# Three levels of completeness for the expert tiles, mixed tiles four apart, and a wait at every eighth x scatter

### What is the reference?

```python
x = x + attn_a(layernorm(x)); x = x + ffn(layernorm(x))
x = x + attn_b(layernorm(x)); x = x + ffn(layernorm(x))

def ffn(xt):                       # E = 16 experts, INTER = 176, TOPK = 4
    scores = softmax(xt @ Wg.T)
    topi = top_k(scores within the 2 best of 4 groups, 4)
    combine = scores at topi, 0 elsewhere
    h = silu(einsum('td,eid->eti', xt, W1)) * einsum('td,eid->eti', xt, W3)
    y = einsum('etd,te->td', einsum('eti,edi->etd', h, W2), combine)
    z = silu(xt @ Ws1.T) * (xt @ Ws3.T) @ Ws2.T
    return y + z
```

### Which lines change?

Tiles are ordered by three levels: full with the first 8, 10 or 12 tiles of tokens, then the rest. The loads of tiles 0 to 15 wait for 32 scatters, of tiles 16 to 23 for 40, of tiles 24 to 31 for 48, and all after for 64. GpSimd issues 48 scatters ahead of the first result store instead of 52, and scatters 8, 16, 24, ... also wait for the landing of the scatter before them (so far each waited for the one before that only). The mixed tiles are 35, 39, ..., 63 instead of 29, 35, ..., 71. The accumulation of the results is as it was.

```diff
-MIX = tuple(range(29, NJ, 6))
+MIX = tuple(range(35, 64, 4))
...
-EARLY_T = 10
-EARLY = 24
-LATE_FIRST = 12
+LEVELS = (8, 10, 12)
+NL = len(LEVELS)
+FIRST_X = 48
...
-            for parity in range(2):
-                sp.wait_ge(sm(f"scat{parity}"), 16 * (EARLY_T * TOPK // 2 + past(f, NT * TOPK // 2)))
             for j in range(NJ):
...
-                if j == EARLY:
-                    for parity in range(2):
-                        sp.wait_ge(sm(f"scat{parity}"), 16 * (NT * TOPK // 2) * (1 + past(f, 1)))
+                for t, first in zip(LEVELS + (NT,), (0,) + tuple(TOPK * t - NE for t in LEVELS)):
+                    if j == first:
+                        for parity in range(2):
+                            sp.wait_ge(sm(f"scat{parity}"), 16 * (t * TOPK // 2 + past(f, NT * TOPK // 2)))
                 load(j)
...
                 if n >= 2:
                     pool.wait_ge(sm(f"scat{n % 2}"), 16 * (n // 2 + past(f, NT * TOPK // 2)))
+                if n > 0 and n % 8 == 0:
+                    pool.wait_ge(sm(f"scat{(n - 1) % 2}"), 16 * ((n + 1) // 2 + past(f, NT * TOPK // 2)))
...
-            for n in range(TH * TOPK, EARLY_T * TOPK + LATE_FIRST):
+            for n in range(TH * TOPK, FIRST_X):
                 scatter(n)
-            late = range(EARLY_T * TOPK + LATE_FIRST, NT * TOPK)
+            late = range(FIRST_X, NT * TOPK)
...
-                ch(dve.tensor_scalar(r[:, 5:6], r[:, 4:5], float(EARLY), lane_late, ALU.min, ALU.subtract))
-                ch(dve.tensor_scalar(r[:, 6:7], r[:, 4:5], float(EARLY), r[:, 3:4], ALU.is_lt, ALU.mult))
-                ch(dve.tensor_tensor(r[:, 7:8], r[:, 4:5], r[:, 5:6], ALU.add))
-                ch(dve.tensor_scalar(r[:, 7:8], r[:, 7:8], r[:, 6:7], r[:, 5:6], ALU.mult, ALU.subtract))
+                ch(dve.tensor_copy(lev_v[:, 0:1], lane))
+                ch(dve.tensor_copy(lev_v[:, 1:NL + 1], s_ps[:, 1, 0:NL]))
+                ch(dve.tensor_tensor(lev_d[:], s_ps[:, 1, NL:2 * NL], lev_v[:, 1:NL + 1], ALU.subtract))
+                ch(dve.tensor_tensor(lev_v[:, 0:NL], lev_v[:, 0:NL], lev_d[:], ALU.add))
+                ch(dve.tensor_tensor(lev_h[:], lev_f[:, 0:NL + 1], lev_f[:, 1:NL + 2], ALU.subtract))
+                ch(dve.tensor_tensor(lev_v[:], lev_v[:], lev_h[:], ALU.mult))
+                ch(dve.tensor_reduce(r[:, 7:8], lev_v[:], X, ALU.add))
...
-                pe.matmul(s_ps[:, 1, 0:1], upper, full[:], start=True, stop=True, skip_group_check=True)\
+                pe.matmul(s_ps[:, 1, 0:NL], upper, full[:], start=True, stop=False, skip_group_check=True)
+                pe.matmul(s_ps[:, 1, NL:2 * NL], ones, full[:], start=False, stop=True, skip_group_check=True)\
                     .then_inc(sm("e_scan"), 1)
```

More of the change, by code:

```diff
@@ L74 @@
 WR = 6
-EARLY_T = 10
-EARLY = 24
-LATE_FIRST = 12
+LEVELS = (8, 10, 12)
+NL = len(LEVELS)
+FIRST_X = 48
 assert (ROWS * TOPK + NE * (HALF - 1)) // HALF <= 2 * NJ <= 2 * P and NJ % XR == 0 and XR == 2 * B
 assert ROWS * TOPK // P <= PLAIN and NE <= 2 * MIXED and MIXED == len(MIX) <= XR
-assert all(j % 2 == 1 and j >= EARLY for j in MIX)
-assert EARLY * P <= EARLY_T * P * TOPK - NE * (P - 1)
+assert all(j % 2 == 1 and j >= TOPK * LEVELS[-1] - NE for j in MIX) and MIXED == len(range(MIX[0], MIX[-1] + 1, 4))
 SCH = [(0, 128), (128, 128), (256, 96)]
@@ L175, in build @@
         yt = xnT2[:, :, :, :].rearrange("p a c t -> p (a c t)").rearrange("p (q e) -> p q e", q=XR)
-        c_f = sb("c_f", [P, 128 + 16 + 256 + NP + 2 * MIXED + 16 + XR + NT + 6])
+        c_f = sb("c_f", [P, 128 + 16 + 256 + NP + 2 * MIXED + 16 + XR + NT + 5])
         c_b = sb("c_b", [P, 128 + 256 + 256 + 256], BF16)
@@ L217, in build @@
         pad_row = sb("pad_row", [P, NE], I32)
-        full = sb("full", [P, 1], BF16)
+        full = sb("full", [P, NL], BF16)
+        lev = sb("lev", [P, NL, NE])
+        lev_r = sb("lev_r", [P, NL])
+        lev_f = sb("lev_f", [P, NL + 2])
+        lev_d = sb("lev_d", [P, NL])
+        lev_v = sb("lev_v", [P, NL + 1])
+        lev_h = sb("lev_h", [P, NL + 1])
         place = sb("place", [P, 2, NP], BF16)
@@ L248, in build @@
         o += XR + NT
-        lane, lane_late, lane_unit = c_f[:, o:o + 1], c_f[:, o + 1:o + 2], c_f[:, o + 2:o + 3]
-        lane_slot = {"f": c_f[:, o + 3:o + 4], "h": c_f[:, o + 4:o + 5]}
-        lane_expert = c_f[:, o + 5:o + 6]
+        lane, lane_unit = c_f[:, o:o + 1], c_f[:, o + 1:o + 2]
+        lane_slot = {"f": c_f[:, o + 2:o + 3], "h": c_f[:, o + 3:o + 4]}
+        lane_expert = c_f[:, o + 4:o + 5]
         ident_b = c_b[:, 0:128]
@@ L1329, in full_tiles @@
                 total = s_ps[:, 0, NT * NE:(NT + 1) * NE]
-                early = s_ps[:, 0, (NT + 1) * NE:(NT + 2) * NE]
+                early = s_ps[:, 0, (NT + 1) * NE:(NT + 1 + NL) * NE].rearrange("p (l e) -> p l e", l=NL)
                 dve.scalar_tensor_tensor(pad_row[:], experts_i, float(REGION), total, ALU.mult, ALU.add)\
                     .then_inc(sm("e_pads"), 1)
-                ch(dve.tensor_scalar(a[:, 0, :], early, 0.5 - HALF, 1.0 / P, ALU.add, ALU.mult))
+                ch(dve.tensor_scalar(lev[:], early, 0.5 - HALF, 1.0 / P, ALU.add, ALU.mult))
                 ch(dve.tensor_scalar(nt[:, 0, :], total, HALF / 2 - 0.5, 1.0 / HALF, ALU.add, ALU.mult))
@@ L1347, in full_tiles @@
                 ch(dve.tensor_tensor(last, first, pairs, ALU.add))
-                rounded(a[:, 0, :])
-                ch(dve.tensor_tensor(a[:, 1, :], a[:, 0, :], first, ALU.add))
+                rounded(lev[:])
+                ch(dve.tensor_tensor(lev[:], lev[:], first.unsqueeze(1).to_broadcast([P, NL, NE]), ALU.add))
                 ch(dve.tensor_scalar(a[:, 2, :], last, lane, None, ALU.is_le))
-                ch(dve.tensor_scalar(a[:, 3, :], a[:, 1, :], lane, None, ALU.is_le))
-                ch(dve.tensor_reduce(r[:, 0:2], a[:, 2:4, :], X, ALU.add))
+                ch(dve.tensor_scalar(lev[:], lev[:], lane, None, ALU.is_le))
+                ch(dve.tensor_reduce(r[:, 0:1], a[:, 2, :], X, ALU.add))
+                ch(dve.tensor_reduce(lev_r[:], lev[:], X, ALU.add))
                 ch(dve.tensor_scalar(r[:, 2:3], r[:, 0:1], float(NE - 1), -float(NE), ALU.min, ALU.add))
-                ch(dve.tensor_tensor(r[:, 3:4], r[:, 2:3], r[:, 1:2], ALU.subtract))
-                ch(dve.tensor_scalar(r[:, 3:4], r[:, 3:4], 1.0 + NE, None, ALU.add))
-                dve.tensor_copy(full[:], r[:, 3:4]).then_inc(sm("e_full"), 1)
+                ch(dve.tensor_scalar(r[:, 3:4], r[:, 2:3], 1.0 + NE, None, ALU.add))
+                ch(dve.memset(lev_f[:, 0:1], 1.0))
+                ch(dve.memset(lev_f[:, NL + 1:NL + 2], 0.0))
+                ch(dve.tensor_scalar(lev_f[:, 1:NL + 1], lev_r[:], -1.0, r[:, 3:4], ALU.mult, ALU.add))
+                dve.tensor_copy(full[:], lev_f[:, 1:NL + 1]).then_inc(sm("e_full"), 1)
             def pair_units():
@@ L1389, in places @@
                 dve.wait_ge(sm("e_scan"), 1 + past(f, 1))
-                ch(dve.tensor_copy(r[:, 4:5], s_ps[:, 1, 0:1]))
-                ch(dve.tensor_scalar(r[:, 5:6], r[:, 4:5], float(EARLY), lane_late, ALU.min, ALU.subtract))
-                ch(dve.tensor_scalar(r[:, 6:7], r[:, 4:5], float(EARLY), r[:, 3:4], ALU.is_lt, ALU.mult))
-                ch(dve.tensor_tensor(r[:, 7:8], r[:, 4:5], r[:, 5:6], ALU.add))
-                ch(dve.tensor_scalar(r[:, 7:8], r[:, 7:8], r[:, 6:7], r[:, 5:6], ALU.mult, ALU.subtract))
+                ch(dve.tensor_copy(lev_v[:, 0:1], lane))
[5 more added lines that the diff above has]
+                ch(dve.tensor_reduce(r[:, 7:8], lev_v[:], X, ALU.add))
                 ch(dve.tensor_tensor(r[:, 7:8], r[:, 7:8], own1[:, 7:8], ALU.add))
@@ L1412, in order @@
                 ch(dve.tensor_scalar(slot_id[:], row[:, 0:NJ], lane_slot[f], None, ALU.add))
-                ch(dve.tensor_scalar(slot_id[HALF:P, MIX[0]:NJ:6], row[HALF:P, NJ:NP], lane_slot[f][HALF:P], None, ALU.add))
+                ch(dve.tensor_scalar(slot_id[HALF:P, MIX[0]:MIX[-1] + 1:4], row[HALF:P, NJ:NP], lane_slot[f][HALF:P], None, ALU.add))
                 ch(dve.tensor_copy(first_row[:, 0:NJ], row[:, 0:NJ]))
@@ L1909, in counts @@
                     first = max(t + 1, hf * TH)
-                    n = (TH if hf == 0 else NT + 1) - first + (1 if hf == 1 and t < EARLY_T else 0)
+                    n = (TH if hf == 0 else NT + 1) - first + (sum(t < first_t for first_t in LEVELS) if hf == 1 else 0)
                     mm = pe.matmul(s_ps[:, 0, first * NE:(first + n) * NE].rearrange("p (n e) -> p n e", n=n), ones,
@@ L1925, in spread @@
                 ps = ps.rearrange("p (a c) -> p a c", a=2)
-                pe.matmul(ps[:, :, MIX[0]:NJ:6], ones, place1[:, :, 0:MIXED], start=False, stop=False, skip_group_check=True)
+                pe.matmul(ps[:, :, MIX[0]:MIX[-1] + 1:4], ones, place1[:, :, 0:MIXED], start=False, stop=False, skip_group_check=True)
                 pe.matmul(ps[:, :, NJ:NP], ones, place1[:, :, MIXED:2 * MIXED], start=False, stop=True,
```

(4 more changed lines are left out.)

### Where does the old version spend its time?

One profiled execution on the slowest core, in us unless ns is written; L12 is line 12 of the kernel. 1 busy time (PEld: TensorE's weight loads), 2 busy tenths in 40 slices (PEclk: granted clock), 3 DMA queues, 4 the chain that ended last, 5 costly groups with the idle time before them and its releaser, 6 DMA issues.

```text
span 1327.1 us, 26055 instructions
## 1 busy us (share of the span) xinstructions
PE 1139.9 (86%) x8706; PEld 610.2 (46%) x8706; DVE 872.8 (66%) x2067; ACT 542.2 (41%) x846; POOL 689.6 (52%) x841
## 2 busy tenths in 40 slices
PE   6897999998899699999477799999878996999990
PEld 2243444443565366566244344444337554666650
DVE  5578988993585145554389799999757733555543
ACT  2123777778531022222032477777864111222210
POOL 4452444444126578867653345555540566887771
PEclk9886999999989799999789899999998998999995
DMA  3523333320644478987664422121026246888868
GB/s 135 157 87 117 113 118 113 112 85 3 245 111 138 148 187 161 160 155 137 128 203 157 144 52 59 54 63 52 15 107 188 76 157 180 179 154 159 155 90 265
DMA packets 145875, 169.84 MB, mean 128 GB/s; under 512 B 20240, under 2 KB 130768, under 8 KB 145232
## 3 DMA queue, kind: packets, MB, share of 16 engines
q1 hardware_dynamic: 115856, 128.79, 33.0%
q0 software_dynamic: 29184, 38.36, 16.9%
q10 hardware_dynamic: 704, 1.02, 0.2%
HBM read 93.29 MB, written 76.18 MB: 128 GB/s over the span
## 4 chain that ended last, share of the span: by engine, by line
PE 56%; DVE 16%; DMA 12%; ACT 6%; issue 5%; SPq 3%; POOL 2%; POOLq 0%; ACTq 0%; DVEq 0%
PE pair_ps L1996 11%; PE o_ps L1761 9%; DMA x_slots<-y_sb,slot_i 9%; ACT arena L849 4%; DVE nm L1123 4%; PE pair_ps L2029 4%; DVE bm L1123 3%; PE pair_ps L2032 3%; PE t_ps L1787 2%; PE pair_ps L1711 2%; PE pair_ps L1592 2%; PE pair_ps L2003 2%; PE pair_ps L1691 2%; PE pair_ps L1716 2%; PE pair_ps L1686 2%
## 5 line engine op out<-in xcount | busy, mean ns | idle before, releaser
L849 ACT ACTIVATE arena<-pair_ps 128x1024 f32<-128x1024 f32 x320 | 322.9, 1024 | 131.4 <-PE pair_ps L1686 76.6
L625 POOL TENSOR_SCALAR_AFFINE_SELECT arena<-arena 128x512 f32<-128x512 f32 (+1 forms) x320 | 175.0, 547 | 241.1 <-ACT arena L849 240.7
L1123 DVE TENSOR_REDUCE nm<-pair_ps 128x2 f32<-128x1024 f32 (+1 forms) x192 | 232.6, 1221 | 33.3 <-PE pair_ps L1735 29.4
L687 POOL DMA_INDIRECT x_slots<-y_sb,slot_i x128 | 124.4, 972 | 164.4 <-DVE slot_i L1321 90.9
L1761 PE MATMUL o_ps<-arena 128*9 128x512 f32 (+7 forms) x2048 | 177.1, 441 | 4.2 <-POOL arena L625 4.1
L1996 PE MATMUL pair_ps<-arena 128*128 x512 | 168.0, 469 | 2.2 <-ACT arena L900 2.2
L1123 DVE TENSOR_REDUCE bm<-pair_ps 128x8 f32<-128x1024 f32 x128 | 155.2, 1217 | 4.2 <-PE pair_ps L1735 1.0
L703 POOL DMA_INDIRECT y_h<-xnT,dest x80 | 125.3, 1567 | 40.0 <-issue 23.1
L703 POOL DMA_INDIRECT y_f<-xnT,dest x80 | 124.6, 1558 | 40.8 <-issue 19.5
L1463 DVE TENSOR_TENSOR arena<-arena,pair_ps 128x128 f32<-128x128 f32 x144 | 41.4, 287 | 119.9 <-ACT arena L905 119.9
L1996 PEld LDWEIGHTS pair_ps<-arena 128*128 128x128 f32 x512 | 93.8, 195 | 43.7 <-issue 6.0
(11 more groups left out here) (275 smaller groups left out, 2004.1 us busy)
## 6 DMA issues: line engine op xcount, KB each, us to landing
arena<-x_slots SPq DMA_DIRECT2D x128, 132.5 KB, 2.9
arena<-in_w SPq DMA_DIRECT2D x4, 2816.0 KB, 19.3
arena<-q_a SPq DMA_DIRECT2D x64, 96.0 KB
arena<-q_b SPq DMA_DIRECT2D x64, 96.0 KB
y_f<-hw SPq DMA_DIRECT2D x11, 512.0 KB, 2.9
y_h<-hw SPq DMA_DIRECT2D x11, 512.0 KB, 3.0
arena<-in_w SPq DMA_DIRECT2D x2, 2048.0 KB, 17.3
arena<-y_f SPq DMA_DIRECT2D x8, 512.0 KB, 9.4
```

The lines of the kernel that those rows point to most:

```text
L625: pool.affine_select(p, p, pattern, ALU.is_ge, 0.0, base=0, channel_multiplier=-1)\
L687: pool.indirect_dma_start(x_slots, bass.IndirectOffsetOnAxis(ap=slot_i[:, t, k:k + 1], axis=0), y_sb[:, t, :], None).then_inc(sm(f"scat{n ...
L849: act.activation(p_ring[:, U % RING, :], pair_ps[:, pair_at("T", n, u)].rearrange("p a c -> p (a c)"), ACT.Exp, scale=SCALE).then_inc(sm(" ...
L1123: dve.tensor_reduce(dst, src, X, ALU.max, negate=not 2 <= u < 4).then_inc(sm("t_max_done"), 1)
```

### How long did it take before?

| what | value |
|---|---|
| time, median of 3 | 1327.57 us |
| profiled execution: time, span | 1328.87 us, 1327.1 us |
| PE busy | 1139.9 us (86%) |
| GpSimd busy | 689.6 us (52%) |
| x scatters (L687) | 128 issues, 124.4 us busy, 2.8 us from issue to landing (median) |
| result stores (L703), stage f | 80 issues, 124.6 us busy, 4.1 us from issue to landing (median, both stages) |
| share of the chain that ended last: PE / DMA x_slots | 56% / 9% |
| SP waits for the landed scatters (L504) | 29.6 us, 2 times |

### Did it help?

The kernel now needs 1.0% more time.

The changed kernel takes 1342.59 us (median of 10 runs, 1340.05 to 1347.64) against 1329.55 us before (10 runs): ratio 1.0105, 95% interval 1.0086 to 1.0125. It is slower by about 13 us. The forecast of 1318.5 us (range 1306 to 1329) missed, and in the wrong direction.

What follows compares the result with a forecast made beforehand. GpSimd's stream of indirect transfers was taken to hold the kernel; two stages at -1 us (front) and -3.5 us (tail) each give -9 us, so 1327.6 becomes about 1318.5 us, range 1306 to 1329 us.

Steps and rivals of the forecast that it cites:

- the head start: Expert tiles in each feed-forward stage: gate opens 13.2 us earlier, less 4 us for waits, so they begin about 9 us earlier.
- the added small DVE operations: On DVE, before the gate opens: the additional small operations end by then and cost nothing.
- where it would be given back: Result store queue: result 16 waits for store 8 to land, leaving about -1 us a stage instead of -9.
- the size of the extra waits: GpSimd queue up to result store 8: some 1.3 us each, five to seven waits, about +7 us.
- what was set against the waits: GpSimd queue up to result store 8: 2.2 us saved before result 0, about 2.3 us by faster interleaved scatters.
- the time from store to result: Result store 8: lands 3.8 us after issue, near 510.1 us, and TensorE stalls until there.
- the tail: End of each stage: last mixed tile 63 instead of 71, last store some 2 us after the result, about -3.5 us.
- strongest way to the other side: Store queue: waits of 2 us or more delay results 5 us a stage past the tail's gain; 1331 us, slower 0.09.

### Why was the prediction wrong?

**Main cause.** The wait of every eighth x scatter for the scatter just before it made the kernel slower. Taken out of the changed kernel, it left 1322.9 us where the changed kernel took 1342.59; put into the kernel before by itself, it made 1347.75 us of 1327.93. The wait stops the one queue of GpSimd that carries the scatters and then the result stores. The stores of results 1 to 9 went out too late for results that were due earlier, their row buffers came free late, and DVE and with it TensorE stood still for them. Times below are counted from the first scatter of a feed-forward stage, f or h.

**Right in its number, partly by luck: the head start.** The prediction had the expert tiles begin about 9 us earlier in each stage, since 32 landed scatters open the first loads instead of 40 (13.2 us), less 4 us for three extra waits. Result 0 came 8.8 us earlier in stage f (76.48 us against 85.24) and 6.6 in stage h. But in stage f the scatters had ceased to set it. The first load went out 7.7 us earlier (59.1 us against 66.8), while TensorE was busy with the shared expert until 61.5 us. With the extra waits taken out the first load went out 13.2 us earlier, at 53.6 us, and result 0 came no sooner, at 76.33 us. The forecast did not have this limit, and its 9 us happens to lie at it. That the added small DVE operations cost nothing holds there: DVE was waiting for TensorE, 2.15 us, when the shared expert ended.

**Right: where it would be given back.** Result 16 needs the row buffer of result 8, whose store has to pass the same queue as all 64 scatters. From result 9 to 17 DVE waited for landed stores, 25.7 us in stage f against 0.6 before. Without the extra waits it still waited 10.2 us, and of 8.9 us of head start only 3.4 were left at result 16. So the change without the waits brings something, but the queue takes over half of it. What the levels bring of that, and what the four scatters fewer ahead of the first store, no run separates.

**Wrong, and the largest miss: the size of the extra waits.** The forecast took them at some 1.3 us each, because scatters go out about 1.4 us apart, and at about 7 us in all up to result store 8. Seven of them lie ahead of that store, so its own 1.3 us would have made 9.1. Measured in stage f, store 8 started after 125.63 us with the waits and after 114.91 without them: 10.7 us (11.7 in stage h). Put into the kernel before alone, they moved it from 117.41 to 128.80 us: 11.4. They decide the sign: without them the change gains 5 us, with them it loses 13.

In the dense stretch of scatters a wait costs more. Scatter 40, with five waits on its way, started after 75.09 us in the changed kernel and after 65.22 without them, 2.0 us each; with the waits put alone into the kernel before it was 72.57 against 64.32, 1.65 us each. The spacing of the issues (1.6 us on average over the first 32) was the wrong measure: it is short because two scatters overlap. Who waits for the newest one waits for its whole way: 2.8 us from issue to landing (median), less the 0.96 us of its own issue. That is 1.8 us and more, seen as waits of 2.4 to 3.3 us at scatters 8 to 40 of stage f, and behind each the queue runs with one transfer in flight until the next is out. The Trainium skill's page "DMA: Bandwidth & Descriptors", section "Anatomy of one DMA — SWDGE (gpsimd) path", puts the fixed part of a DMA from GpSimd at about 2.0 us, mostly completion, plus bytes over 436 GB/s: for the 132.5 KB of a scatter an estimate of 2.3 us, where the trace has 2.4 at the least and 2.8 in the median. By it too, one transfer in flight cannot keep a pace of 1.4 us.

**Wrong: what was set against the waits.** The forecast took 2.2 us off for the wait before result 0 and 2.3 us for faster scatters between the stores, 4.5 in all. With the extra waits left out, store 8 started 2.5 us earlier than before (114.91 against 117.41; 1.2 in stage h). So where the forecast had the store 7 - 4.5 = 2.5 us later, it went out 10.7 - 2.5 = 8.2 us later.

**Wrong: the time from store to result.** The forecast let a store land 3.8 us after its issue starts, the figure of the last, undisturbed store. In the crowded stretch result 16 followed store 8 by 5.3 us: 1.5 us more. With the 5.7 us by which store 8 was later than forecast this makes 7.2 of the 7.5 us by which result 16 came later than before. The forecast had result 16 about even (510.1 us against 510.0) and still entered 1 us gained a stage; nothing in its rows gives that us.

**Left out: what the stop itself costs.** While TensorE stood still between matmuls its granted clock fell; in the 6 us behind the last stop it was 0.51 (the 1.2 GHz level), where the kernel before had 1.00, and a group of eight matmuls took 3.37 us instead of 2.53. The page "TensorE: Matmul & The Clock Gate" of the Trainium skill, section "What's actually happening", says that the clock depends on how busy the array has been; the trace agrees. Its price behind result 16 was small: by result 18 stage f had lost 0.4 us more (7.5 to 7.9). Another 1.9 us were lost from there to the last pair of results (9.8); from 522 to 560 us the clock was 1.00, and what took them is open. Stage h lost only 0.2 us behind result 16 (8.7 to 8.8).

**Wrong size: the tail.** With the last mixed tile at 63 instead of 71 the forecast took 3.5 us off each stage. From the start of the last results to the last store it became 3.52 us instead of 5.22: 1.7 us, and as much in stage h. The forecast let the last store start some 2 us after the row of results began, but that row holds two results, and their two stores follow each other 1.86 us apart. Moved alone, the mixed tiles gave a ratio of 0.9991 (0.9973 to 1.0008), which is no gain that can be told from none.

Taken together, a stage was forecast at -1 - 3.5 = -4.5 us and came to 9.8 - 1.7 = 8.1 us longer in stage f and 7.1 in stage h.

The strongest way to the other side that the prediction named, extra waits of 2 us or more each that delay the store queue by more than the tail gives back, is in kind what happened. It was put at 1331 us and slower at a chance of 0.09; 1342.59 us came.

### What carries over to other kernels?

A wait for the newest of the transfers in flight is priced by its time to landing, not by the spacing of the issues, and it is paid on everything that the same queue carries afterwards. Opening a gate earlier pays only as far as the next shared resource follows: before moving it, work out what the consumer is still busy with and when each of its buffers comes free again. Where several edits go in together, time the one that looks harmless by itself.

### What did the runs show that was not expected?

The least issue gap of 0.30 us and the 0.96 us of a scatter's issue (median) stayed the same in all kernels. What varied was the landing: one wait for the newest scatter, at scatters 8 to 40, took 2.3 to 4.4 us over the three kernels that have it, for the same 132.5 KB. The clock did not fall behind every stop of TensorE. Stage f of the changed kernel has three, of 3.78, 3.08 and 4.24 us before a second layer. The four matmuls right behind them took 1.13, 1.12 and 2.07 us, and the next eight of the first layer 3.33, 2.53 and 3.37 us: the granted clock was 0.67 from 498.3 to 503.0 us, a few matmuls behind the first stop, 1.00 from 506.2 to 511.0, behind the second, and 0.51 from 515.5 to 522.0, right behind the third.
